# Seven products of quarters in the feed forward and the out projection

**Trace summary.** One profiled execution on the slowest core, in us unless ns is written; L12 is line 12 of the kernel. 1 busy time (PEld: TensorE's weight loads), 2 busy tenths in 40 slices (PEclk: granted clock), 3 DMA queues, 4 the chain that ended last, 5 costly groups with the idle time before them and its releaser, 6 DMA issues.

```text
span 3816.5 us, 58476 instructions; the slowest of 8 cores (3800.8 to 3816.5 us)
## 1 busy us (share of the span) xinstructions
PE 3657.2 (96%) x22330; PEld 1947.1 (51%) x22330; DVE 1747.2 (46%) x3579; ACT 1013.1 (27%) x1216; POOL 119.7 (3%) x228
## 2 busy tenths in 40 slices
PE   4589799999999999999999999999999999999999
PEld 3355455555555555555555555544444444444444
DVE  5254366677777777777777777610000101111111
ACT  4233233433443444334344344310010000000000
POOL 0000000000000000000000000000000000000000
PEclk8889899999999999999999999999999999999999
DMA  9546455666666666666666666686446745455552
GB/s 249 125 120 138 115 132 135 138 152 162 155 160 155 153 160 163 152 156 152 162 152 161 157 152 159 144 185 145 91 89 145 178 114 130 122 124 127 119 133 61
DMA packets 161663, 545.63 MB, mean 143 GB/s; under 512 B 17074, under 2 KB 60098, under 8 KB 124002
## 3 DMA queue, kind: packets, MB, share of 16 engines
q0 software_dynamic: 30832, 255.43, 35.9%
q1 hardware_dynamic: 121330, 277.96, 24.1%
q10 hardware_dynamic: 9216, 8.39, 0.7%
HBM read 726.79 MB, written 69.73 MB: 209 GB/s over the span
## 4 chain that ended last, share of the span: by engine, by line
PE 87%; DVE 5%; ACT 3%; DMA 2%; issue 2%; SPq 1%; DVEq 0%; ACTq 0%
PE bank L529 60%; PE bank L820 22%; DMA xt<-x_win 1%; PE bank L744 1%; DVE bst L857 1%; DVE cacc L894 1%; ACT xh L1258 1%; PE bank L715 1%; PE bank L749 1%; PE bank L727 1%; DVE dd L1116 1%; DMA nr<-scr_n 1%; SPq L304 1%; SPq L438 1%; ACT sq L1415 0%
## 5 line engine op out<-in xcount | busy, mean ns | idle before, releaser
L529 PE MATMUL bank<-xn,wr 128*128 128x512 bf16 (+2 forms) x13984 | 2619.0, 345 | 56.3 <-ACT hbc L1271 47.2
L529 PEld LDWEIGHTS bank<-xn,wr 128*128 128x128 bf16 x13984 | 1350.9, 98 | 1175.4 <-issue 80.5
L820 PE MATMUL bank<-nr,wo 128*128 128x512 bf16 x4096 | 885.9, 379 | 8.4 <-DMA nr<-scr_n 6.8
L820 PEld LDWEIGHTS bank<-nr,wo 128*128 128x128 bf16 x4096 | 400.9, 98 | 493.4 <-issue 11.7
L1238 DVE TENSOR_TENSOR tmpo<-bank,gl 128x512 f32<-128x512 f32 x64 | 44.3, 692 | 1181.4 <-PE bank L820 1165.5
L894 DVE SCALAR_TENSOR_TENSOR cacc<-hbc,convw_sb,cacc 128x1056 f32<-128x1056 f32 (+2 forms) x240 | 320.4, 1335 | 26.4 <-DVE cacc L891 0.9
L1157 DVE SCALAR_TENSOR_TENSOR stt<-stt,eal,bank 128x64 f32<-128x64 f32 x896 | 211.9, 277 | 47.7 <-DVE stt L1157 0.5
L1116 DVE TENSOR_SCALAR dd<-lbc,nacs 128x128 f32<-128x128 f32 x1024 | 206.0, 282 | 0.0
L1298 ACT ACT_TABLE_LOAD x72 | 92.4, 1283 | 379.3 <-DVE cacc L894 379.3
L1271 ACT ACTIVATE hbc<-bank 128x352 f32<-128x352 f32 (+1 forms) x240 | 109.2, 458 | 293.4 <-PE bank L529 293.4
L1401 ACT ACTIVATE stb<-stt 128x512 bf16<-128x512 f32 x128 | 80.9, 632 | 291.0 <-DVE stt L1157 291.0
(11 more groups left out here) (117 smaller groups left out, 1510.5 us busy)
## 6 DMA issues: line engine op xcount, KB each, us to landing
wr<-w_in_s POOLq DMA_DIRECT2D x145, 1024.0 KB, 10.9
lbc<-scr_acs SPq DMA_DIRECT2D x64, 1024.0 KB, 6.4
wo<-w_out_s POOLq DMA_DIRECT2D x32, 2048.0 KB, 15.9
wr<-w_ffn_s POOLq DMA_DIRECT2D x32, 1024.0 KB, 9.1
xt<-x_win SPq DMA_DIRECT2D x9, 2048.0 KB, 20.1
xt<-x_oth SPq DMA_DIRECT2D x8, 2048.0 KB, 13.1
gcb<-scr_G SPq DMA_DIRECT2D x64, 256.0 KB, 4.1
gcb<-scr_C SPq DMA_DIRECT2D x64, 256.0 KB, 4.6
```

Of the source, the lines that this page charges most:

```text
L529: mm = pe.matmul(pb[:, 0:n], wr[i % 4][:, k * 128:(k + 1) * 128], xn[:, k * W + c0:k * W + c0 + n], start=(k == 0), stop=(k == 31 and extr ...
L820: mm = pe.matmul(bank[p][:, :], wo[o % 3][:, k * 128:(k + 1) * 128], nrm(k, hf * 512, 512), start=(k == 0), stop=(k == 63), skip_group_che ...
```

**Timings so far.**

- time, median of 3: 3816.83 us (3814.45 to 3816.93)
- the profiled execution's own time: 3818.07 us
- its span (slowest core, core 1): 3816.5 us
- spans of the eight cores: 3800.8 to 3816.5 us
- TensorE busy: 3657.2 us, 96%
- VectorE busy: 1747.2 us, 46%
- ScalarE busy: 1013.1 us, 27%
- mean granted TensorE clock: 0.982 to 0.984
- out projection's first to last product: 2918.7 to 3810.9 us

**Task.**

```python
xn = _layernorm(x, axis=-1)                      # 4096 channels
# Mamba-2: ... y (8192 channels), gated, group-normed:
normed = xr.reshape(b, L, INTER) * norm_weight
s = normed @ out_proj_w.T                        # 8192 -> 4096
base = xn @ W.T + b                              # 4096 -> 4096
t = jnp.einsum('bsd,erd->bser', xn, A)
lora = jnp.einsum('bser,eor,be->bso', t, B, routing) * SCALING
g = _silu(base + lora)
x = x + s * g
```

**Patch.** From the feed forward's third slab on, two slabs are taken together. The contraction tiles are split into even and odd, the weights of the pair into four quarters, the tokens into two halves, and each group `z` makes its four output quarters from seven products of 16 matmuls where there were eight. Five sums of weight quarters are made on VectorE for each pair, and the combinations of the results on ScalarE (three copies out of PSUM) and VectorE. Five sums of token quarters are made once for the feed forward, in `x1`, `x6`, `x7` and in place in `xn`; for the out projection they are made with the norm and stored as seven operands in `scr_q`, which replaces `scr_n`. The out projection goes over its pairs twice, first with contraction tiles 0 to 31, then with 32 to 63: `z` runs from 0 to 14 in the feed forward, from 15 to 30 in the first pass and from 31 to 46 in the second. The first pass stores residual plus its gated part in `scr_o1`, the second loads that. The operands are loaded by ScalarE's queue before `z` = 15 and before `z` = 31, each when its product of the group before is done. Every gate, residual and output piece is now 128x512, in rings of eight. The slab buffers stay four of 128x4096; the two of a group are free when its last product is done.

```diff
...
-    scr_n = scratch("scr_n", [NB, 128, T], BF16)
+    scr_q = scratch("scr_q", [2, 7, 128, 16 * 512], BF16)
+    scr_o1 = scratch("scr_o1", [32, 128, T], F32)
...
-        NR1, NP = 27, 9
...
-        ob = [at(f"ob{i}", T, F32, Z + 83968 + 4096 * i) for i in range(2)]
-        tmpo = at("tmpo", 512, F32, Z + 92160)
-        nr2 = at("nr2", 36 * T, BF16, XZ)
-        nr3 = at("nr3", T, BF16, Z + 16384)
-        wo = [at("wo0", 8192, BF16, Z), at("wo1", 8192, BF16, WZ + 16384), at("wo2", 8192, BF16, WZ)]
...
+        s1 = at("s1", 2048, BF16, Z + 8192)
+        s2 = at("s2", 2048, BF16, Z + 12288)
+        s5 = at("s5", 2048, BF16, Z + 22528)
+        x1 = at("x1", 8192, BF16, Z + 26624)
+        x6 = at("x6", 8192, BF16, Z + 43008)
+        x7 = at("x7", 8192, BF16, Z + 59392)
+        c1 = at("c1", 512, F32, Z + 75776)
+        c3 = at("c3", 512, F32, Z + 77824)
+        c4 = at("c4", 512, F32, Z + 79872)
+        cu = at("cu", 512, F32, Z + 81920)
+        ct = at("ct", 512, F32, Z + 83968)
...
         slabs += [w_ffn_s[o] for o in range(32)]
+        slabs += [w_out_s[o][:, 0:4096] for o in range(32)]
+        slabs += [w_out_s[o][:, 4096:8192] for o in range(32)]
...
+        ORDER = [1, 3, 4, 2, 5, 7, 6]
...
+        ZF, ZP, ZN = 15, 31, 47
+        tok4 = xn[:, :].rearrange("p (k e t) -> p k e t", e=2, t=W)
+        quarter = {11: tok4[:, :, 0, 128:640], 12: tok4[:, :, 0, 640:1152],
+                   21: tok4[:, :, 1, 128:640], 22: tok4[:, :, 1, 640:1152]}
+        def wide(t):
+            return t[:, :].rearrange("p (k t) -> p k t", t=512)
+        operand = {1: wide(x1), 6: wide(x6), 7: wide(x7), 2: quarter[11], 3: quarter[12], 4: quarter[21],
+                   5: quarter[22]}
+        def raw(z):
+            i = 148 + 2 * z
+            return [wr[(i + e) % 4][:, :].rearrange("p (k e c) -> p k e c", e=2, c=128) for e in range(2)]
+        def bank_of(z, j):
+            return bank[(5 * z + 5 + j) % 8]
+        OUTPUTS = [(1, 0), (0, 1), (0, 0), (1, 1)]
+        def slab_and_half(z, n):
+            e, hf = OUTPUTS[n]
+            pair = z + 1 if z < ZF else z - ZF if z < ZP else z - ZP
+            return 2 * pair + e, hf
...
+                if b % 2 == 0:
+                    return
+                half, k = divmod(b // 2, 16)
+                sl = slice(512 * k, 512 * k + 512)
                 sp.wait_ge(v_norm, b + 1)
-                sp.dma_start(out=scr_n[b], in_=nb[b % 2][:, :]).then_inc(d_ns[b % 2], 16)
+                sp.dma_start(out=scr_q[half, 1][:, sl], in_=nb[0][:, 0:512]).then_inc(d_nq, 16)
+                sp.dma_start(out=scr_q[half, 4][:, sl], in_=nb[1][:, 512:1024]).then_inc(d_nq, 16)
+                for j, m in enumerate((1, 6, 7, 3, 4)):
+                    sp.wait_ge(v_nq, 5 * (b // 2) + j + 1)
+                    sp.dma_start(out=scr_q[half, m - 1][:, sl], in_=nq[j][:, :]).then_inc(d_nq, 16)
...
+            for b in range(56, 64, 2):
+                norm_load(b)
+                norm_load(b + 1)
+                norm_store(b + 1)
...
+            def fetch(n):
+                i = n % RING
+                o, hf = slab_and_half(ZF + n // 4, n % 4)
...
+                sp.dma_start(out=gl[i][:, :], in_=scr_gg[o][:, sl]).then_inc(d_glx[i], 16)
+                if n < 64:
+                    sp.dma_start(out=ob[i][:, :], in_=xt_own[o * 128:(o + 1) * 128, sl]).then_inc(d_glx[i], 16)
+                else:
+                    sp.wait_ge(d_ob[n % RING], 16 * ((n - 64) // RING + 1))
+                    sp.dma_start(out=ob[i][:, :], in_=scr_o1[o][:, sl]).then_inc(d_glx[i], 16)
...
+            sp.wait_ge(d_nq, 112 * 32)
+            sp.wait_ge(t_m, 7 * ZF)
...
+            for n in range(128):
+                i = n % RING
+                o, hf = slab_and_half(ZF + n // 4, n % 4)
+                sl = slice(hf * 512, (hf + 1) * 512)
+                sp.wait_ge(v_ob, n + 1)
+                if n < 64:
+                    sp.dma_start(out=scr_o1[o][:, sl], in_=ob[i][:, :]).then_inc(d_ob[i], 16)
+                else:
+                    sp.dma_start(out=outT[o * 128:(o + 1) * 128, sl], in_=ob[i][:, :]).then_inc(d_ob[i], 16)
+                if n >= 2 and n - 2 + RING < 128:
+                    fetch(n - 2 + RING)
...
             def slab(i):
-                if i >= 4:
+                if 4 <= i < 152:
                     gp.wait_ge(t_g, last_group(i - 4) + 1)
+                elif i >= 152:
+                    gp.wait_ge(t_m, 7 * ((i - 152) // 2 + 1))
                 gp.dma_start(out=wr[i % 4][:, :], in_=slabs[i]).then_inc(d_w[i % 4], 16)
...
+            for i in range(20, NS):
                 slab(i)
...
+            for n in range(24):
+                if n < 8:
+                    product(GA + n // 4, 145, *HALVES[n // 4], n % 4)
+                else:
+                    plain_product(*first_pair[(n - 8) // 2], n % 2)
+                side(63 + n // SPB, n % SPB)
...
+            def seven(z):
+                low = z < ZF
+                w0, w1 = raw(z)
+                weights = {1: s1[:, :].rearrange("p (k c) -> p k c", c=128), 3: w0[:, :, 0, :], 4: w1[:, :, 1, :],
+                           2: s2[:, :].rearrange("p (k c) -> p k c", c=128),
+                           5: s5[:, :].rearrange("p (k c) -> p k c", c=128), 7: w0[:, :, 1, :], 6: w1[:, :, 0, :]}
+                sums = {1: 1, 3: 1, 4: 1, 2: 2, 6: 3, 5: 4, 7: 5}
+                place = {1: 0, 3: 1, 4: 2, 2: 3, 5: 4, 7: 0, 6: 1}
+                for n, m in enumerate(ORDER):
+                    pb = bank_of(z, place[m])
+                    pe.wait_ge(v_s, 5 * z + sums[m])
+                    if m == 1 and z == 0:
+                        pe.wait_ge(v_y1, 127)
...
+                    if m == 2 and z == 0:
+                        pe.wait_ge(a_ev, GA + 6)
+                    if m in (2, 5) and z >= 1:
+                        pe.wait_ge(v_c, 4 * z - (1 if m == 2 else 0))
+                    if m == 7:
+                        pe.wait_ge(a_c, 3 * z + 1)
+                    if m == 6:
+                        pe.wait_ge(a_c, 3 * z + 2)
+                    if z == 0:
+                        pe.wait_ge(v_xs, {1: 1, 3: 3, 4: 5, 2: 1, 5: 1, 7: 4, 6: 2}[m])
+                    if z in (ZF, ZP):
+                        pe.wait_ge(d_q[m - 1], 16 if z == ZF else 32)
+                    if m == 7 and low:
+                        pe.wait_ge(v_u, z + 1)
+                        o, hf = slab_and_half(z, 0)
+                        low_rank(bank_of(z, 3), o, hf).then_inc(t_l, 1)
+                    if m == 6 and low:
+                        pe.wait_ge(v_t, z + 1)
+                        o, hf = slab_and_half(z, 1)
+                        low_rank(bank_of(z, 4), o, hf).then_inc(t_l, 1)
+                    added = m in (7, 6)
+                    for k in range(16):
+                        mm = pe.matmul(pb[:, :], weights[m][:, k, :], operand[m][:, k, :],
+                                       start=(k == 0 and not added), stop=(k == 15), skip_group_check=True)
+                    if added and low:
+                        o, hf = slab_and_half(z, 2 if m == 7 else 3)
+                        mm = low_rank(pb, o, hf)
+                    mm.then_inc(t_m, 1)
+            for z in range(ZN):
+                seven(z)
...
+                    b11, b12 = nb[0][:, 0:512], nb[0][:, 512:1024]
+                    b21, b22 = nb[1][:, 0:512], nb[1][:, 512:1024]
+                    ve.tensor_tensor(nq[0][:, :], b11, b22, ALU.add).then_inc(v_nq, 1)
+                    ve.tensor_tensor(nq[1][:, :], b11, b12, ALU.add).then_inc(v_nq, 1)
+                    ve.tensor_tensor(nq[2][:, :], b21, b22, ALU.add).then_inc(v_nq, 1)
+                    ve.tensor_tensor(nq[3][:, :], b12, b22, ALU.subtract).then_inc(v_nq, 1)
+                    ve.tensor_tensor(nq[4][:, :], b21, b11, ALU.subtract).then_inc(v_nq, 1)
             ve.wait_ge(v_pad, 3)
             for b in range(NB + 1):
...
-                    ve.wait_ge(t_o, n + 1)
-                    if hf == 0:
-                        ve.wait_ge(d_gl[i], 16 * (o // 2 + 1))
-                        ve.wait_ge(d_xo[i], 16 * (o // 2 + 1))
-                    if n > 0:
-                        ve.wait_ge(v_ob, n)
-                    ve.tensor_tensor(tmpo[:, :], bank[n % 8][:, :], gl[i][:, sl], ALU.mult).then_inc(v_tmp, 1)
-                    ve.wait_ge(v_tmp, n + 1)
-                    ve.tensor_tensor(ob[i][:, sl], ob[i][:, sl], tmpo[:, :], ALU.add).then_inc(v_ob, 1)
+            def sums_a(z):
+                w0, w1 = raw(z)
+                i = 148 + 2 * z
+                for e in range(2):
+                    ve.wait_ge(d_w[(i + e) % 4], 16 * ((i + e) // 4 + 1))
+                if z > 0:
+                    ve.wait_ge(t_m, 7 * (z - 1) + 4)
+                ve.tensor_tensor(s1[:, :].rearrange("p (k c) -> p k c", c=128), w0[:, :, 0, :], w1[:, :, 1, :], ALU.add
+                                 ).then_inc(v_s, 1)
```

(197 more changed lines are left out.)

71 lines of the change are left out of this document (28 added, 43 removed).

**Effect.** New time over old: 0.9956, so close to no change.

The changed kernel took 3800.28 us (median of 6) against 3816.88 us, ratio 0.9956 with a 95% interval of 0.9939 to 0.9973: faster by 17 us, where 752 matmuls left out are worth 162. The times left are 3797.5 to 3801.0 us after (median 3798.8) and 3814.5 to 3816.9 us before.

The account below looks back on a forecast made before the run. TensorE was taken to bound the two changed products. 162 + 8 - 64 - 12 - 15 - 10 - 5 gave a gain of 64 us, shaded to 59, so 3758 us, range 3712 to 3815.

Parts of the forecast that it names:

- The matmuls left out, 162 us: Feed forward and out projection: 47 groups leave out 752 matmuls at 0.2156 us each, a gain of 162 us.
- The scan stage, "the norm's extra sums and stores get 5 us": Norm in the scan stage: its added sums and stores were given a cost of 5 us.
- The operand loads, 64 us: Both boundaries: seven 2 MB loads take 73 us, the last wanted after 41, so 32 us lost twice, 64 us.
- The start of the feed forward, 12 us: Feed forward start: five token sums and five weight sums have some 11 us of lead, a stall of about 12 us.
- Late slabs, 25 us: Groups waiting on slab pairs, three sums and a subtraction: 1 us a group, 15 us, plus 10 us for out projection.
- The old waits, 8 us: Old boundary: 8 us of waits there go away, a gain.
- VectorE's fit beside TensorE: Each group: about 16 us of VectorE work fits in 24 us of TensorE, off the path.
- The strongest way to slower: Slab pairs land after 25 us: 47 groups wait 4 us each, boundaries 50 us each, about 3952 us; slower had chance 0.08.

**Why the prediction was wrong.**

3758 us was predicted with a range of 3712 to 3815, and 3800 was measured: inside the range and in the forecast direction, but a gain of 17 us where 59 was forecast. The main cause of the small gain is that of the 162 us of matmuls left out two places gave nearly all back. The two places where the operands of the out projection are loaded (fourteen loads) cost 80 us, and five small VectorE sums in the scan stage, far ahead of the products that were changed, cost 57. With both left out the kernel took 3661 us, 154 less than before the change.

- **The matmuls left out, 162 us: right.** The products kept 0.2155 us each, and the kernel without the two losses shows the rest.
- **The scan stage, "the norm's extra sums and stores get 5 us": the step that failed.** It was a guess at the size, made without reading the place. VectorE is busy 73% of that stage, but it goes through its block in one chain, and TensorE's second transposes wait for the token product `xdt` in it. Between norm and token products there was no room: TensorE had waited 1.1 us in all for `xdt`, and in its timeline VectorE did not stop there. The sums put 1.9 us into that chain for each pair of blocks, and it went nearly straight through: 45 us of waits of TensorE where there had been 1, and the scan stage ended at 2522.8 instead of 2465.9 us. With the sums left out and all stores kept the kernel took 3743 us (0.9810 of the kernel before); with the same sums made in the next block in a place where VectorE had waited for TensorE it took 3746 us (0.9813, interval 0.9785 to 0.9842). That they were sums on VectorE and not stores, and their place and not their amount, is shown by these two.
- **The operand loads, 64 us: right mechanism, too small by 16.** One size, 73 us of loading against the 41 us after which the last operand is wanted, stood for both boundaries. From the first issue to TensorE's last wait it was 74.8 us at the first, which cost 34 us, and 87.2 at the second, which cost 46: there the residual traffic took 17 us of the 16 engines' time, against 2 at the first. Left out, the loads gave 78 to 84 us back. The rate of 200 GB/s was a mean that fitted the first boundary in part by luck: while slabs were in flight the loads had 8% of the engines (0.28 MB in 12 us), afterwards 98% (4.07 MB in 13 us). Halving the loads gave back only 37 us of the 80, since the slabs' 24 us at each boundary stayed.
- **The start of the feed forward, 12 us: right.** The first group of seven products took 36.8 us where a plain one takes 25.0. Of the 12 us, 7.5 are TensorE's waits for two of the token sums; the two products of 16 matmuls behind them took 5.0 and 5.3 us instead of 3.6.
- **Late slabs, 25 us: too large by 17.** The thirteen plain groups of the feed forward lost 8 us, the out projection's plain groups nothing; only in the feed forward does the last product of a group wait for the subtraction behind the slab sums.
- **The old waits, 8 us, and VectorE's fit beside TensorE: right.** The loads of the whole scan output, for which TensorE waited 6.8 us before (core 1), are gone. Groups of the out projection run at 24.17 us with VectorE at 62%.
- **The strongest way to slower did not happen.** It had slabs landing after 25 us and each group waiting; the page has them at 13.2, and the plain groups of the out projection did not wait. Its 50 us for a boundary came near at the second (46 us).

In a sum: 162 - 80 - 57 - 12 - 8 is 5 us; with the 8 us of the old boundary 13, and 17 were measured. That the loads, too small by 16, and the late slabs, too large by 17, cancel is luck; it leaves the scan stage, too small by 52, as nearly the whole miss.

**What to carry to other kernels.**

Work added to an engine that is busy three quarters of a stage is priced by the gap at the very place in its chain where it goes, and the trace shows that gap. Here five operations on VectorE cost 57 us at the end of a block, where neither engine had waited for the other, and nothing that shows (3746 against 3743 us without them) a few instructions later, behind the token products, where VectorE had stood 1.6 us. Where an algorithm with fewer products needs other operands, count their bytes against the time in which they can land, beside everything that is in flight then; here 14.7 MB against 41 us, twice, cost half of the saving, and the slabs and residuals beside them made a part of it that did not shrink with the loads.

**What the runs showed of the hardware.**

- Queues that compete for the DMA engines got about the same number of packets, not of bytes: 249 beside 288 in 12 us, and 166, 168 and 168 with three queues in 8 us. A packet of a casting slab load (7.4 KB on average) took 0.73 us of an engine, one of an operand load (1 KB) 0.05 us, so the operand loads moved 0.28 MB in the 12 us and the slabs 1.84.
- The issue of a transfer can hold its engine: three 2 MB loads into `xn`, in rows of 1 KB, kept ScalarE's queue for 40 us at the first boundary and 56 us at the second. At the first, the gates of the group before waited behind them (39.8 us).
- A stall cost more than its idle time. These rows of core 0 are the 25 us stretches with the lowest granted clock at the two boundaries, and the product behind the longest wait; columns of the first two: time, busy us (instructions) of TensorE, of its weight loads, of VectorE, ScalarE and GpSimd, granted clock, DMA share, GB/s.

```profile
...
2950.00:2975.00 25.00, 10.18 (x32) 3.69 (x32) 0.00 (x0) 2.88 (x4) 0.00 (x0) 0.66 1.00 259
...
3375.00:3400.00 25.00, 6.35 (x16) 2.14 (x16) 0.00 (x0) 0.00 (x0) 0.00 (x0) 0.57 0.97 295
...
```

```profile
...
3387.05 6.35 PE L925 MATMUL bank<-xn,wr 128*128 128x512 bf16 x16 [23.94 <-DMA xn<-scr_q]
...
```

The granted clock averaged 0.66 and 0.57 of full speed there, a mix of the two levels of 1.2 and 2.4 GHz, where it had been 1.00 before TensorE stood. After the wait of 23.9 us the 16 matmuls took 6.35 us, and after the next one of 7.3 us 6.38, where 3.62 is usual. The second boundary lost 46 us: 38.0 of waits for loads, 1.7 for a weight sum, and 5.5 in these two products.
